# A four-layer cross-attention kernel: the context stage dissolved into the first two attention stages, and the gated queries computed ahead of the keys

**Trace summary.** How to read it: one execution, slowest core, us unless ns; L and a number is a source line. 1 busy time by engine, 2 the same in 40 slices (tenths; PEclk the granted TensorE clock), 3 DMA queues, 4 the chain that set the end, 5 groups by cost and what they waited for, 6 DMA issues and landing times. The chain is left out here.

```text
span 3271.2 us, 51336 instructions
## 1 busy us (share of the span) xinstructions
PE 3003.7 (92%) x18052; PEld 2752.5 (84%) x18052; DVE 1776.1 (54%) x4341; ACT 1675.8 (51%) x4143; POOL 1088.7 (33%) x883
## 2 busy tenths in 40 slices
PE   4569999999789988899999999989999999999699
PEld 4568988899678877889999999978899999999487
DVE  5368989888555665344444444453444444444531
ACT  2368878888444553444445445424444444444250
POOL 0133333232211103244535445431445454443200
PEclk7689999999899998999999999999999999999799
DMA  8543333321366637654434444346445345343111
GB/s 278 177 99 102 82 94 83 96 79 60 97 187 164 178 105 203 157 120 107 109 93 118 104 96 121 92 129 177 108 101 125 88 111 120 83 103 78 31 52 55
DMA packets 328777, 372.92 MB, mean 114 GB/s; under 512 B 197532, under 2 KB 248904, under 8 KB 328528
## 3 DMA queue, kind: packets, MB, share of 16 engines
q1 hardware_dynamic: 328528, 369.68, 42.5%
HBM read 277.54 MB, written 92.06 MB: 113 GB/s over the span
## 5 line engine op out<-in xcount | busy, mean ns | idle before, releaser
L2399 DVE TENSOR_TENSOR wide_pc_l<-wide_C,wide_pc_h 128x448 fp32r<-128x448 f32 x256 | 160.0, 625 | 384.2 <-ACT wide_pc_h L2047 384.2
L2187 PE MATMUL wide_A<-wide_ctx_h,wide_wk_l 128*128 128x376 f32 x1024 | 346.1, 338 | 0.0
L2187 PE MATMUL wide_A<-wide_ctx_l,wide_wk_h 128*128 128x376 f32 x1024 | 343.7, 336 | 0.0
L2187 PE MATMUL wide_A<-wide_ctx_h,wide_wk_h 128*128 128x376 f32 x1024 | 343.4, 335 | 0.0
L2373 DVE SCALAR_TENSOR_TENSOR wide_k_l<-wide_A,wide_vecs,wide_k_h 128x375 fp32r<-128x375 f32 x256 | 155.5, 608 | 340.2 <-ACT wide_k_h L2016 340.1
L872 DVE CUSTOM_DVE_ANT_0 gqa_probs<-gqa_S,gqa_mask 112x375 f32<-112x375 f32 x512 | 278.7, 544 | 91.9 <-PE gqa_S L708 89.5
L585 ACT ACTIVATE gqa_probs<-gqa_probs,gqa_neg_max 112x375 f32<-112x375 f32 x512 | 310.0, 605 | 17.1 <-DVE gqa_neg_max L872 17.1
L2173 PE MATMUL wide_C<-wide_pt_h,wide_nat_l 125*128 125x448 f32 x768 | 286.5, 373 | 17.0 <-DVE wide_pc_l L2399 14.3
L716 PE MATMUL gqa_T<-ident,gqa_probs 112*125 112x112 f32 x1536 | 260.7, 279 | 44.2 <-ACT gqa_probs L585 25.6
L716 PEld LDWEIGHTS gqa_T<-ident,gqa_probs 112*125 112x125 f32 x1536 | 232.6, 191 | 81.2 <-ACT gqa_probs L585 45.0
L2016 ACT ACTIVATE wide_k_h<-wide_A,wide_vecs 128x375 fp32r<-128x375 f32 x256 | 146.9, 574 | 294.5 <-PE wide_A L2187 292.1
(11 more groups left out here) (394 smaller groups left out, 8356.2 us busy)
## 6 DMA issues: line engine op xcount, KB each, us to landing
wide_ctx_raw<-ctx_transposed SPq DMA_DIRECT2D x64, 752.0 KB, 10.0
wide_nat_raw<-in_ctx SPq DMA_DIRECT2D x64, 750.0 KB
wide_q<-wide_queries SPq DMA_DIRECT2D x64, 448.0 KB, 13.9
mha_k_s<-mha_keys SPq DMA_DIRECT2D x96, 188.0 KB, 3.3
wide_queries<-wide_pt_h SPq DMA_DIRECT2D x64, 224.0 KB, 2.9
wide_queries<-wide_pt_l SPq DMA_DIRECT2D x64, 224.0 KB, 3.6
wide_o<-wide_appended SPq DMA_DIRECT2D x64, 224.0 KB, 6.6
gqa_ctx_raw<-ctx_transposed SPq DMA_DIRECT2D x16, 752.0 KB, 4.4
```

Of the source, the lines that this page charges most:

```text
L2187: last = pe.matmul(A[t % 2][:, 0:KEYS], l[:, c, cols], r[:, c, :], start=c == 0 and k == 0, stop=c == DC - 1 and k == 2)
L2399: vec.tensor_tensor(w_pc_l[:, c, :, cols], C[c % 2][:, 0:4 * L].rearrange("p (j l) -> p j l", j=4), w_pc_h[:, c, :, cols], ALU.subtract).t ...
```

**Starting point.**

| | before |
|---|---|
| median of 3 runs | 3267.36 us (3266.0 to 3270.64) |
| profiled execution, its own time | 3272.97 us |
| span of the profiled execution | 3271.2 us, mean granted TensorE clock 0.96 |
| PE, PEld busy | 3003.7 us (92%), 2752.5 us (84%) |
| DVE, ACT, POOL busy | 1776.1 us (54%), 1675.8 us (51%), 1088.7 us (33%) |
| DMA | 372.92 MB, mean 114 GB/s |

**Reference program.**

```
# layers 0 and 1 (grouped, 32 query heads of 16 share 8 key/value heads)
q = x @ Wq + bq;  k = ctx @ Wk + bk;  v = ctx @ Wv + bv
x = layer_norm(softmax(q k^T / 4 + mask) v @ Wo + bo + x)
# layer 2 (gated, 16 heads of 32; weights are stored transposed)
c = layer_norm(ctx) * ln_gamma + ln_beta
x = x + tanh(gate) * (softmax(q(x) k(c)^T / sqrt(32)) v(c)) @ Wo
# layer 3 (wide, 16 heads of 128): two attentions with an appended key, then a feed-forward block
```

**Change tried.** The context stage is gone. The grouped stage reads the rows of the context itself: batches 0 and 1 are turned in its prologue, batches 2 to 7 in slots 6, 8, 10 and 12 of steps 0 to 5. The turned batch lands in the tile from which GpSimd splits it, and is stored to DRAM for the later stages. DVE and GpSimd compute two numbers per context row (the inverse deviation, and the mean times it), which are stored too; there is no normalised copy. The weights of the gated layer are turned in slots 6 and 12 of steps 8 to 15, two quarters of a weight in each step. In the gated stage GpSimd turns each loaded raw context into the normalised one with three more operations per quarter. The rows and queries of batches 4 to 7 move into the prologue of the gated stage, ahead of the keys. The splits of the first Wo move to later slots, query buffers are shared with the output tile, and the values' tile is laid out more densely. In the order of transfers the context loads of both stages move against the stacked queries and keys.

```diff
-        prepare_context(nc, a, scratch_ctx, scratch_norm, scratch_w, X, ident, minus_half)
-        gqa_attention(nc, a, scratch_ctx, X, ident, minus_half)
-        gated_attention(nc, a, scratch_norm, scratch_w, X, ident)
+        gqa_attention(nc, a, scratch_ctx, scratch_stat, scratch_w, X, ident, minus_half)
+        gated_attention(nc, a, scratch_ctx, scratch_stat, scratch_w, X, ident)
...
-        turn_at = {(0, 2): 4, (0, 5): 5, (0, 8): 6, (0, 11): 7, (3, 20): 8, (4, 20): 9, (5, 5): 10, (5, 20): 11,
-                   (7, 20): 12, (8, 20): 13, (9, 5): 14, (9, 20): 15}
+        turn_at = {(0, 0): 4, (0, 3): 5, (0, 6): 6, (0, 20): 7, (3, 20): 8, (4, 20): 9, (5, 3): 10, (5, 20): 11,
+                   (7, 20): 12, (8, 20): 13, (9, 3): 14, (9, 20): 15}
...
-        piece_at = {(0, 7 + c): (1, c) for c in range(4)} | {(0, 28 + c): (2, c) for c in range(4)}
+        piece_at = {(0, 12 + 2 * c): (1, c) for c in range(4)} | {(1, (4, 8, 10, 12)[c]): (2, c) for c in range(4)}
...
+        context_slots, weight_slots = (6, 8, 10, 12), (6, 12)
+
+        def context_bank(n, c):
+            return (Sb[0], Sb[1], A, R)[c] if n == 0 else (R, A)[c % 2] if n == 1 else E
+
...
+            def load_rows(n):
+                if n >= 1:
+                    sp.wait_ge(ctx_turned, 4 * n)
+                    sp.wait_ge(rows_stat, 3 * n)
+                src = a["ctx_2048"][n].rearrange("(t p) d -> p t d", p=KT)
+                sp.dma_start(nat[0:L], src[0:L]).then_inc(nat_landed[0], 16)
+                sp.dma_start(nat[L:KT], src[L:KT]).then_inc(nat_landed[1], 16)
...
+            def load_gated(f):
+                if f == 0:
+                w = a["L2_xattn_" + ("Wq", "Wk", "Wv", "Wo")[f // 4]].rearrange("(t p) d -> p t d", p=P)
+                sp.dma_start(stage_kv[:, 0], w[:, :, f % 4 * P:(f % 4 + 1) * P]).then_inc(w_landed, 16)
...
+            load_rows(0)
+            sp.dma_start(X[:, 0:4], a["x"][0:4].rearrange("b l d -> l b d")).then_inc(x_landed[0], 16)
...
+            store_context(0)
+            load_rows(1)
...
             for t in range(4):
                 load_stacks(0, t)
-            load_context(1)
+            load_rows(2)
+            store_context(1)
             load_wo(0, 0)
             load_norm(0)
...
+                if n >= B:
+                    f = 2 * (n - B)
+                    load_gated(f + 1)
+                    store_gated(f)
+                    if f + 2 < 16:
+                        load_gated(f + 2)
...
                     load_stacks(n + 1, 1)
+                if n + 2 < B:
+                    store_context(n + 2)
+                    if n + 3 < B:
+                        load_rows(n + 3)
...
+                if n < B:
+                    pool.wait_ge(ctx_made, 4 * n + c + 1)
...
+            def finish_statistics(n):
+
+                pool.wait_ge(rows_var, n + 1)
+                pool.tensor_tensor(ctx_rows[:, 0], ctx_rows[:, 0], minus_half[0:KT], ALU.pow).then_inc(rows_rstd, 1)
+                pool.wait_ge(rows_rstd, n + 1)
+                pool.tensor_tensor(ctx_rows[:, 1], ctx_moments[:, :, 0], ctx_rows[:, 0], ALU.mult).then_inc(rows_made, 1)
+
...
+            def context(n, c):
+                act.wait_ge(ctx_turned, 4 * n + c + 1)
+                if n >= 1:
+                    act.wait_ge(ctx_lo, 4 * (n - 1) + c + 1)
+                    act.wait_ge(ctx_stored, 16 * n)
+                act.activation(ctx_raw[:, c, 0:S], context_bank(n, c)[:, 0:S], ACT.Copy).then_inc(ctx_made, 1)
...
+                    for c in range(DC):
+                        if n + 2 < B and s == context_slots[c] + 1:
+                            context(n + 2, c)
+                    for half in range(2):
+                        if n >= B and s == weight_slots[half] + 1:
+                            gated_weights(2 * (n - B) + half)
...
+                for t in range(3):
+                    last = pe.transpose(context_bank(n, c)[:, t * KT:(t + 1) * KT], nat[:, t, c * P:(c + 1) * P],
+                                        ident[0:KT, 0:KT])
+                last.then_inc(ctx_turned, 1)
...
+            def gated_weights(f):
+                take("E", w_copied, f + 1)
+                pe.wait_ge(w_landed, 16 * f + 16)
+                for t in range(DC):
+                    last = pe.transpose(E[:, t * P:(t + 1) * P], stage_kv[:, 0, t, :], ident[:])
+                last.then_inc(w_turned, 1)
...
+                for c in range(DC):
+                    if n + 2 < B and s == context_slots[c]:
+                        context(n + 2, c)
+                for half in range(2):
+                    if n >= B and s == weight_slots[half]:
+                        gated_weights(2 * (n - B) + half)
...
+            for c in range(DC):
+                context(0, c)
...
+            pe.wait_ge(q_lo, 3)
+            for c in range(DC):
+                context(1, c)
...
+                vec.bn_stats(ctx_stats[:], nat[:, t, :]).then_inc(rows_stat, 1)
+                vec.wait_ge(rows_stat, 3 * n + t + 1)
+                vec.bn_aggr(ctx_moments[:, t], ctx_stats[:]).then_inc(rows_moment, 1)
...
+                    if s in (8, 10, 11):
+                        row_statistics(n + 2, (8, 10, 11).index(s))
+                    elif s == 12:
+                        row_variance(n + 2)
...
+            return (o_h[:], o_l[:]) if u % 2 else (q_h[:], q_l[:])
...
-                sp.dma_start(ctx_raw[:].rearrange("p c k -> p (c k)"), scratch_norm[n]).then_inc(ctx_landed, 16)
+                sp.dma_start(ctx_raw[:].rearrange("p c k -> p (c k)"), scratch_ctx[n]).then_inc(ctx_landed, 16)
+                sp.dma_start(row_stat[:], scratch_stat[n:n + 1].broadcast_to([P, 2, S])).then_inc(stat_landed, 16)
...
             load_weights(0)
+            load_context(0)
+            for dst, name in (gamma, "L2_xattn_ln_gamma"), (beta, "L2_xattn_ln_beta"):
+                sp.dma_start(dst[:], a[name].rearrange("(c p) -> p c", p=P), allow_slow_non_contiguous=True)\
+                  .then_inc(norm_landed, 16)
             load_weights(1)
-            load_context(0)
             sp.dma_start(gate[:], a["L2_xattn_gate"].rearrange("(o d) -> o d", o=1).broadcast_to([L, 1]))\
...
-            for u in range(4):
+            for u in range(8):
                 store_queries(u)
             for k in range(4):
                 store_keys(k)
                 if k < 2:
                     load_stacks(k)
-            load_context(1)
+                if k == 0:
...
                 load_stacks(4 * n + 2)
+                if n + 2 < B:
+                    load_context(n + 2)
...
-                    if n + 2 < B:
-                        load_context(n + 2)
...
+                rows = ctx_raw[:, c, 0:S]
+                pool.tensor_tensor(rows, rows, row_stat[:, 0], ALU.mult).then_inc(scaled_rows, 1)
+                pool.wait_ge(scaled_rows, 4 * n + c + 1)
+                pool.tensor_tensor(rows, rows, row_stat[:, 1], ALU.subtract).then_inc(centred, 1)
+                pool.wait_ge(centred, 4 * n + c + 1)
+                pool.tensor_scalar(rows, rows, gamma[:, c:c + 1], beta[:, c:c + 1], ALU.mult, ALU.add).then_inc(normed, 1)
...
+                norm_context(0, c)
                 split_context(0, c)
+            for c in range(DC):
+                norm_context(1, c)
             for c in range(DC):
                 split_context(1, c)
...
+                if k == 4:
+                    act.wait_ge(q_ready, 4)
...
             for u in range(4):
                 query(u)
+                row(u + 4)
             for c in range(DC):
                 piece(2, c)
+            for u in range(4, 8):
...
-            for u in range(4):
+            for u in range(8):
+                if u == 3:
+                    for k in range(4, 8):
+                        turn_rows(k)
                 for part in range(6):
...
```

More of the change, by code:

```diff
@@ L274, in gqa_attention @@
         ctx_h, ctx_l = (sb(n, [P, DC, KEYS], F32R) for n in ("ctx_h", "ctx_l"))
-        q_h, q_l = (sb(n, [P, 2, 4 * L], F32R) for n in ("q_h", "q_l"))
+        nat = sb("nat", [KT, 3, D])
+        ctx_stats, ctx_moments, ctx_rows = sb("ctx_stats", [KT, 6]), sb("ctx_moments", [KT, 3, 2]), sb("ctx_rows", [KT, 2, 3])
+        q_h, q_l = (sb(n, [P, 4 * L], F32R) for n in ("q_h", "q_l"))
         k_h, k_l = (sb(n, [P, KEYS], F32R) for n in ("k_h", "k_l"))
@@ L347, in ago, with query_parts @@
             return m // NH, m % NH
+        (ident_made, ctx_turned, ctx_made, ctx_stored, rows_stat, rows_moment, rows_var, rows_rstd, rows_made, stat_stored,
+         w_landed, w_turned, w_copied, w_stored, pad_cleared) = (sem(n) for n in (
+             "ident_made", "ctx_turned", "ctx_made", "ctx_stored", "rows_stat", "rows_moment", "rows_var", "rows_rstd",
+             "rows_made", "stat_stored", "w_landed", "w_turned", "w_copied", "w_stored", "pad_cleared"))
+        nat_landed = [sem(f"nat_landed{u}") for u in range(2)]
+        x_landed = [sem(f"x_landed{u}") for u in range(2)]
```

(150 more changed lines are left out.)

266 lines of the change are left out of this document (73 added, 193 removed).

**After the run.** The edit saved 1.6% of the run time.

The changed kernel takes 3214.22 us (3214.05 to 3215.08), the kernel before 3267.36 us: a ratio of 0.9844, 95% interval 0.9829 to 0.9859, or 53 us less. The forecast was 3204 us, in a range of 3178 to 3238 us. The profiled execution has a span of 3212.1 us, 59.1 us under that of before (3271.2 us).

What follows compares the result with a forecast made beforehand. TensorE was taken to bound the grouped and gated steps, with the context stage wholly on the path. The terms -95 + 32 - 12 + 8 + 4 = -63 us gave 3204 us, range 3178 to 3238 us.

Steps and rivals of the forecast that it cites:

- 95 us off the head: Start of the kernel: the 106 us of the context stage go, the grouped prologue stretches by some 11 us; -95 us.
- gave 32 us back: Full grouped steps: 17 us of context turns, 10.05 us of weight turns and 5 us of in-order waits; +32 us.
- the 11 us that stay of the 106: Grouped prologue: two contexts of 2.76 us each and about 1.5 MB more of early loads stretch it by some 11 us.
- 17 us for turning six contexts: Grouped steps: six contexts at 2.76 us each add 17 us of TensorE, nearly all of it paid.
- 10 us for the weights: Grouped steps: turning the gated layer's weights adds 10.05 us of TensorE, nearly all of it paid.
- 12 us off for the first output weights (Wo): Grouped steps: Wo is wanted later, so its stall of 13.03 us and a second like it should shrink; -12 us.
- the 5 us that it added for waits on context rows and weights: Grouped steps: in-order waits on context rows and weights add 5 us.
- +8 us for the queries in the prologue: Gated stage: moving four batches of queries into the prologue is neutral but for a bubble; about +8 us.
- +4 us for the normalisation on GpSimd: Gated stage: three more GpSimd operations per quarter, 12 us per batch, may be late at the first two batches; +4 us.
- The gap that the prediction feared: Gated prologue: a bubble while one h tile is rewritten, about +8 us.
- The strongest way to the other side: Grouped steps: 5 us of waiting on SP's single queue in each of 16 steps, 80 us, would give about 3284 us.

**Why the prediction was right, and which of its terms were not.**

**The main cause.** The context stage lay on the path with its whole length. It ended where the grouped stage turned its first row, at 106.5 us; in the changed kernel that row is turned at 9.2 us. A kernel with the context stage left out, and nothing put in its place, took 0.9686 of the time before, 103 us less; its first score came 95.7 us earlier, and 10.7 us more fell in the last attention stage (below). The changed kernel took 0.9844, so that about half of this was given back by the work that it put elsewhere. The prediction had this balance: it took 95 us off the head (measured to the first score: 96.4 us, from 150.72 to 54.37) and gave 32 us back. It forecast 3204 us, and 3214.22 us was measured. Its reason for the 11 us that stay of the 106 was another: it let the prologue of the grouped stage start at once and lengthened it by the new turns and loads. That prologue grew by 1.0 us, and 9.2 us pass before its first row is turned.

**In part luck.** In the traces the grouped steps took 22 us more than the prediction gave them, the gated stage 6 us less, and the wide stage 12.6 us less where the prediction had nothing. The last two cancel most of the first. Without the fall in the wide stage the change would have been worth some 46 us in the traces, still within the stated range.

**The grouped steps: too low.** The prediction gave 17 us for turning six contexts and 10 us for the weights, and the turns took 13.5 and 9.7 us of TensorE. This part was about right. It also took 12 us off for the first output weights (Wo), which are wanted later; their waits fell from 24.1 to 7.06 us, 17 us less. The step that failed is the 5 us that it added for waits on context rows and weights. A wait of 11.12 us for context rows and three for queries (5.25, 12.13 and 6.57 us) came instead, 35.1 us together. TensorE's idle time grew by 22.1 us, and the steps took 42.3 us more instead of 20 us. The term was put for the new instructions on TensorE, and not for what the new transfers do to the old ones in the one queue. The wait of 11.12 us was still 9.48 us with the stores of the row statistics left out; its load is issued only behind the 16 loads of stacked queries and keys (at 59.12 us).

**Which transfers.** Each batch stores two numbers per context row, 750 single elements of 4 bytes. With these stores and the waits for them left out, the grouped steps fell from 758.1 to 733.1 us and the kernel from 0.9844 to 0.9782 of the time before. They are 3 KB per batch beside a context of 750 KB, and they cost about 20 us. The count of packets under 512 B is 203,932 with them and 197,852 without, a difference of 6,080 for 6,000 elements. The Trainium skill, page "DMA: Bandwidth & Descriptors", section "Rules for kernel authors", says of a strided or non-contiguous last dimension: "Lowers to one descriptor per element". The packet counts agree. A pair of these stores held SP's queue for 5.33 us in one step and 13.20 us in another, and the load of the output bias (bo) behind the first of these was issued in 4.31 us where it needs 0.38 us without them.

**How a late store became a wait.** The queries of the grouped layers now share one pair of buffers, so that ScalarE may copy a query only after the three stores of the one before have landed. The kernel before with this sharing alone took 0.999 of its time (0.9978 to 1.0001), that is, nothing. The changed kernel with a second pair for two of the queries lost the waits of 5.25 and 12.13 us and took 743.4 instead of 758.1 us for its steps. The stores of the query ahead of the longer wait were issued as late there as in the changed kernel, 23.5 us behind the load of context rows in the same step (23.2 us). So the shared buffer cost nothing where the stores landed in time, and these two waits needed both, the shared buffer and the late stores. Which new transfer makes a store late differs: without the stores of the row statistics the query's stores were issued 8.8 us sooner and the wait of 12.13 us fell to 3.25 us, and that of 6.57 us is gone, but that of 5.25 us stayed (6.08 us). What causes it among the other new transfers was not separated. ScalarE then stands in the middle: TensorE's rows name ScalarE as the engine waited for, and only ScalarE's own waits name the transfer.

**The gated stage: a fair sum of two wrong terms.** The prediction gave +8 us for the queries in the prologue and +4 us for the normalisation on GpSimd; measured were +18.9 us in the prologue and -12.6 us in the steps, +6.3 us in all. With the queries put back into the steps, the stage took 11.1 us more in the prologue than before the change (49.9 against 38.8 us) and 2.6 us more in the steps, and the keys waited 9.56 us for GpSimd's first context. So by these traces the normalisation, with the loads in their new order, costs 13.7 us, three times the forecast, and moving the queries wins 7.3 us where a loss of 8 us was forecast. Only one kernel has the queries put back; the gated stage took 369.4 to 370.0 us in four kernels with the queries moved, and 363.0 to 366.5 us in three without the normalisation, so that the cost of 13.7 us can be 10 us. The gap that the prediction feared, while the tile of turned rows is rewritten, is there:

```profile
842.46 1.83 PE L1493 MATMUL mha_S<-mha_h_h,mha_wq_l 128*128 128x448 f32 x4 [7.79 <-DVE mha_h_l L1597]
```

But it and the moved queries fill time in which TensorE would have waited for the context anyway.

**What was not forecast.** The wide stage, whose code is the same, took 12.6 us less in the trace. The whole traces differ by 6 us more than the medians, and in which stage those lie is not known. The fall goes with the context stage: the wide stage took 1867.2 and 1868.2 us in two kernels that have it and 1855.6 to 1864.2 us in six that do not, 1857.5 us in the one that only leaves it out. The changed kernel with an unused DRAM tensor allocated in the place of the old normalised contexts took 1863.6 us, and a kernel without the tensor 1864.2 us, so that the place in DRAM is not shown to be the cause. The cause stays open.

**The strongest way to the other side** was that the single queue would cost 5 us in each of 16 steps. The queue was indeed where the change lost most beyond its own work, but the five waits over 5 us all lie in the first half of the steps (76 to 384 us).

**What to carry to other kernels.**

A stage that only prepares data and that nothing overlaps is worth its whole length, here 97 us. Work moved out of it into full steps is paid at the price of the engine that fills them, here 23 us of TensorE; with the waits that the move brought the steps took 42 us more. So count what the move adds to the one queue of transfers: stores of 3 KB per batch in single elements cost about 20 us here, because transfers behind them in the queue went out late. Where a buffer is shared to make room, look at which store frees it, and what now stands ahead of that store.

**What the hardware showed that was not expected.**

Stores of 3 KB, 750 elements of 4 bytes in two transfers, had issues that lasted up to 13.20 us for the pair, and the issues of ordinary loads behind them were slower than without them (bo 4.31 us for 0.38 us, four pieces of Wq 4.85 us for 2.24 us). The longest pair in SP's timeline of the changed kernel:

```profile
68.71 13.20 SPq L254 DMA_DIRECT2D ctx_statistics<-gqa_ctx_rows  x2
```

On GpSimd the normalisation of a quarter of 128x375 took 0.98, 0.98 and 0.68 us; for the whole second batch, with the splits, it was 17.2 us (871.29 to 888.45 us), and the first keys of that batch waited for it twice, 4.37 and 1.95 us. GpSimd had stood idle for 29.29 us before it: the load of that context was issued only at 864.76 us, behind the stores of eight queries and of the first key. So what was late was the load's place in the queue as much as GpSimd's speed.
